# Drives of a selective scan: some moved to TensorE, as products with diagonals of B

## The diff under test

In blocks 1 to 7 (batch 0, all but its first block) TensorE makes the drives of steps 3, 5, 8, 10 and 13, and in blocks 24 to 31 (the last batch) those of steps 4, 8 and 13. To that end `du` is turned once a block (eight transposes, copied to SBUF by ScalarE), and for each such state ScalarE makes eight 128x128 diagonal matrices of `B[n]` once a batch; the drive is then eight matmuls of 128x128 by 128 columns, straight into `row`, and the scan reads it there with no multiplication on VectorE or GpSimd. GpSimd keeps steps 1, 6, 11 and 14 in these blocks. So in batch 0 GpSimd loses steps 3 and 8 and VectorE the multiplications of 5, 10 and 13; in the last batch GpSimd loses step 3, which VectorE takes, and VectorE loses 4, 8 and 13. The load of the dense weights `w_o`, whose place holds the diagonals of batch 0, moves from block 1 to block 8, and some pieces of other work move by a section.

```diff
+DIAGONALS_AT = {(0, 3): (0, 3), (0, 5): (0, 5), (0, 8): (0, 8), (0, 12): (0, 10), (0, 13): (0, 13),
+                (NBLK - NE - 1, 12): (B - 1, 4), (NBLK - NE, 2): (B - 1, 8), (NBLK - NE, 6): (B - 1, 13)}
...
 SPREAD_OUT = (((2, 3, 4, 4), (5, 6, 7, 8), (9, 10, 11, 12)), (6, 10, 14), (6, 10, 15))
 IN_ONE_GO = (((5,), (8,), (12,)), (7, 10, 14), (7, 10, 15))
+IN_TWOS = (((3, 3, 5, 5), (6, 6, 8, 8), (10, 10, 11, 11)), (6, 9, 13), (7, 10, 14))
 def front_plan(E):
+    if ON_PE[E] and len(HALVES[E]):
+        return IN_TWOS
     return SPREAD_OUT if E < LATE and E % NE < NE - 1 else IN_ONE_GO
...
-ON_POOL = [tuple(n for n in B_ROWS if n != 8 or len(HALVES[E]) > 1) for E in range(NBLK)]
+DIAGONALS = {0: (3, 5, 8, 10, 13), B - 1: (4, 8, 13)}
+ON_PE = [DIAGONALS.get(E // NE, ()) if E else () for E in range(NBLK)]
+POOL_ROWS = {0: (1, 6, 11, 14), B - 1: (1, 6, 11, 14)}
+ON_POOL = [POOL_ROWS[E // NE] if ON_PE[E] else tuple(n for n in B_ROWS if n != 8 or len(HALVES[E]) > 1) for E in range(NBLK)]
...
-                if E == 1 and m in range(3, 3 + NE):
+                if E == NE and m in range(3, 3 + NE):
+                    sp.wait_ge(b_ready, R_INDEX[K_STEPS[K_BEFORE[NE] - 1]] + 1)
                     sp.dma_start(w_o[:, m - 3, :], t_in["w_o"][:, m - 3, :]).then_inc(dense_in, 16)
...
+            def turn_du(E, h):
+                bank = du_bank(E, h)
...
+                if h == 0:
+                    pe.wait_ge(du_ready, E + 1)
+                for c in range(NE // 2):
+                    last = nc.tensor.transpose(bank[:, c * P:(c + 1) * P], du[:, E % 2, h * H + c * P:h * H + (c + 1) * P], ident[:, :])
+                last.then_inc(du_turned, 1)
...
+            def times_b(E, n):
+                b, q = E // NE, E * DS + n
+                pe.wait_ge(diagonal_ready, diagonals_before(b, n))
+                pe.wait_ge(duT_ready, 2 * T_BEFORE[E] + 2)
+                pe.wait_ge(scan_done, q - 1)
+                for c in range(NE):
+                    at = slice(c * P, (c + 1) * P)
+                    last = nc.tensor.matmul(row[n % 2][:, at], duT(E)[:, at], diagonal(b, n)[:, at], start=True, stop=True)
+                last.then_inc(b_ready, 1)
...
+                if (E, m + 1) in K_INDEX:
+                    times_b(E, m + 1)
...
+                if m == 15 and E + 1 < NBLK and ON_PE[E + 1]:
+                    turn_du(E + 1, 0)
+                    if E + 1 < NE:
+                        turn_du(E + 1, 1)
+                if m == 0 and E >= NE and ON_PE[E]:
+                    turn_du(E, 1)
...
+            def make_diagonal(b, n):
...
+                for c in range(NE):
+                    last = nc.scalar.activation(diagonal(b, n)[:, c * P:(c + 1) * P], ident[:, :], ACT.Copy, scale=bT[:, c, n:n + 1])
+                last.then_inc(diagonal_ready, 1)
+            def take_du(E, h):
+                act.wait_ge(du_turned, 2 * T_BEFORE[E] + h + 1)
+                if T_BEFORE[E]:
+                    act.wait_ge(b_ready, R_INDEX[K_STEPS[K_BEFORE[E] - 1]] + 1)
...
+                nc.scalar.activation(duT(E)[:, half(h)], du_bank(E, h)[:, :], ACT.Copy).then_inc(duT_ready, 1)
...
             def scan(E, n):
...
-                    dve.wait_ge(dve_drive, i + 1)
+                    if (E, n) in K_INDEX:
+                        dve.wait_ge(b_ready, i + 1)
+                    else:
+                        dve.wait_ge(dve_drive, D_INDEX[E, n] + 1)
                     factor, term = decay[:, i % DECAYS, :], row[n % 2][:, :]
```

More of the change, by code:

```diff
@@ L52, with gate_at, sizes_at @@
 IN_ONE_GO = (((5,), (8,), (12,)), (7, 10, 14), (7, 10, 15))
+IN_TWOS = (((3, 3, 5, 5), (6, 6, 8, 8), (10, 10, 11, 11)), (6, 9, 13), (7, 10, 14))
 def front_plan(E):
+    if ON_PE[E] and len(HALVES[E]):
+        return IN_TWOS
     return SPREAD_OUT if E < LATE and E % NE < NE - 1 else IN_ONE_GO
+def gate_at(E):
+    if E % NE == NE - 1 and E // NE + 1 < B:
+        return (5, 6) if E // NE + 1 in DIAGONALS else (4, 5)
+    return ((3, 4) if E < NE else (4, 5)) if ON_PE[E] else (2, 3)
+def sizes_at(E):
+    if E % NE == NE - 1 and E // NE + 1 < B:
+        return (7, 8) if E // NE + 1 in DIAGONALS else (6, 7)
+    return ((1, 2) if E < NE else (2, 3)) if ON_PE[E] else (0, 1)
 COMPLETE = [[U for U, h in (HALVES[E - 1][2:] if E else []) + HALVES[E][:2] if h == 1] for E in range(NBLK)]
 B_ROWS = (1, 3, 6, 8, 11, 14)
-ON_POOL = [tuple(n for n in B_ROWS if n != 8 or len(HALVES[E]) > 1) for E in range(NBLK)]
+DIAGONALS = {0: (3, 5, 8, 10, 13), B - 1: (4, 8, 13)}
+ON_PE = [DIAGONALS.get(E // NE, ()) if E else () for E in range(NBLK)]
+POOL_ROWS = {0: (1, 6, 11, 14), B - 1: (1, 6, 11, 14)}
+ON_POOL = [POOL_ROWS[E // NE] if ON_PE[E] else tuple(n for n in B_ROWS if n != 8 or len(HALVES[E]) > 1) for E in range(NBLK)]
 P_STEPS = [(E, n) for E in range(NBLK) for n in ON_POOL[E]]
-D_STEPS = [(E, n) for E in range(NBLK) for n in range(DS) if n not in ON_POOL[E]]
+K_STEPS = [(E, n) for E in range(NBLK) for n in ON_PE[E]]
+R_STEPS = [(E, n) for E in range(NBLK) for n in range(DS) if n not in ON_POOL[E]]
+D_STEPS = [s for s in R_STEPS if s not in K_STEPS]
 P_INDEX = {s: i for i, s in enumerate(P_STEPS)}
+K_INDEX = {s: i for i, s in enumerate(K_STEPS)}
+R_INDEX = {s: i for i, s in enumerate(R_STEPS)}
 D_INDEX = {s: i for i, s in enumerate(D_STEPS)}
 P_BEFORE = [sum(len(ON_POOL[e]) for e in range(E)) for E in range(NBLK + 1)]
-D_BEFORE = [DS * E - P_BEFORE[E] for E in range(NBLK + 1)]
-SPREAD = tuple(n for n in range(DS) if n not in ON_POOL[NBLK - 1])
+K_BEFORE = [sum(len(ON_PE[e]) for e in range(E)) for E in range(NBLK + 1)]
+R_BEFORE = [DS * E - P_BEFORE[E] for E in range(NBLK + 1)]
+D_BEFORE = [R_BEFORE[E] - K_BEFORE[E] for E in range(NBLK + 1)]
+T_BEFORE = [sum(bool(ON_PE[e]) for e in range(E)) for E in range(NBLK + 1)]
+SPREAD = tuple(n for n in range(DS) if any(s[1] == n for s in D_STEPS))
 Places = namedtuple("Places", "turned routed gates masks sums xnT")
@@ L114, in program @@
         a = sb("a", [P, NE, DS + 1])
+        bT = sb("bT", [P, NE, 2 * DS])
         sel = sb("sel", [96, len(SPREAD), P], BF16)
@@ L178, in program @@
         first_split = sem("first_split")
+        b_turned, bT_ready, diagonal_ready, du_turned, duT_ready = (sem(n) for n in (
+            "b_turned", "bT_ready", "diagonal_ready", "du_turned", "duT_ready"))
         dt_ready, v_copied, delta_ready, du_ready = (sem(n) for n in ("dt_ready", "v_copied", "delta_ready", "du_ready"))
@@ L213, in front_bank, with diagonal, duT, du_bank @@
         def front_bank(E, i):
-            return bank_a if front_plan(E) is SPREAD_OUT and i != 1 else bank_b
+            return bank_a if front_plan(E) is not IN_ONE_GO and i != 1 else bank_b
+        def diagonal(b, n):
+            if b == 0:
+                return w_o[:, DIAGONALS[0].index(n), :]
+            return (b_rows[:, 1, :], b_rows[:, 3, :], conv[:, 0, :])[DIAGONALS[b].index(n)]
+        def duT(E):
+            return w_o[:, len(DIAGONALS[0]), :] if E < NE else conv[:, 1, :]
+        def du_bank(E, h):
+            return bank_a if E < NE and h == 1 else bank_b
+        def diagonals_before(b, n):
+            return (DIAGONALS[b].index(n) + 1 if n is not None else 0) + (len(DIAGONALS[0]) if b else 0)
         block = stack.enter_context(nc.Block())
@@ L280, in load_b @@
                 sp.wait_ge(bc_out, 16 * (b + 1))
+                if (b * NE, B_ROWS[i]) not in P_INDEX:
+                    return
                 last = max([0] + [P_INDEX[s] + 1 for s in P_STEPS if s[0] < b * NE and s[1] == B_ROWS[i]])
@@ L482, in spread, with turn_b @@
                     last = nc.tensor.matmul(row[n % 2][:, half(h)], sel[:, SPREAD.index(n), :], parts[:, E // NE % 2, half(h)], start=True, stop=True)
+                last.then_inc(b_ready, 1)
+            def turn_b(b, bank):
+                if b == 0:
+                    take_bank_a()
+                else:
+                    take_bank_b()
+                pe.wait_ge(xd_copied, 2 * b + 2)
+                for c in range(NE):
+                    last = nc.tensor.transpose(bank[:, c * 2 * DS:(c + 1) * 2 * DS], xd[0:2 * DS, c * P:(c + 1) * P], ident[0:2 * DS, 0:2 * DS])
+                last.then_inc(b_turned, 1)
+                (freed_a if b == 0 else freed)[0] = bT_ready, 1 if b == 0 else 2
+            def turn_du(E, h):
+                bank = du_bank(E, h)
+                if bank is bank_a:
+                    take_bank_a()
+                else:
+                    take_bank_b()
+                if h == 0:
[3 more added lines that the diff above has]
+                last.then_inc(du_turned, 1)
+                (freed_a if bank is bank_a else freed)[0] = duT_ready, 2 * T_BEFORE[E] + h + 1
+            def times_b(E, n):
[6 more added lines that the diff above has]
+                    last = nc.tensor.matmul(row[n % 2][:, at], duT(E)[:, at], diagonal(b, n)[:, at], start=True, stop=True)
                 last.then_inc(b_ready, 1)
@@ L624, in section @@
```

(62 more changed lines are left out.)

## The computation

```python
B, L, DM = (4, 1024, 512)            # batches, steps in time, width of the context
DS, DI = (16, 1024)                  # states, channels
x = jnp.einsum('ed,bld->bel', in_proj_w, ctx)
u = jax.nn.silu(causal_conv_of_4_taps(x) + conv_b[None, :, None])
x_dbl = jnp.einsum('ke,bel->bkl', x_proj_w, u)          # 32 rows for delta, 16 of B, 16 of C
delta = jax.nn.softplus(jnp.einsum('er,brl->bel', dt_proj_w, dt_lo) + dt_proj_b[None, :, None])
# for each state n, in time:
#   state = state * exp(delta * A[:, n]) + (delta * u) * B[n]
#   y += state * C[n]
y = (y + D[None, :, None] * u) * silu(layernorm(x_in))
x = x_in + y.T
# then, on layernorm(x): a dense 1024x1024 layer and, of 8 low-rank experts, the two best by a router
x = x + dense(layernorm(x)) + fused_experts(layernorm(x))
```

## Where the time went without the edit

| what | value |
| --- | --- |
| median of 3 runs | 2049.84 us (2047.81 to 2057.35) |
| the profiled execution's own time, and its span | 2057.73 us, 2055.7 us |
| VectorE busy | 1789.9 us, 87% |
| GpSimd busy | 1729.5 us, 84% |
| TensorE busy (matmuls) | 1767.3 us, 86% |
| ScalarE busy | 1260.2 us, 61% |
| mean granted TensorE clock | 0.916 |

### One profiled run, no edit

How to read it: one execution, slowest core, us unless ns; L and a number is a source line. 1 busy time by engine, 2 the same in 40 slices (tenths; PEclk the granted TensorE clock), 3 DMA queues, 4 the chain that set the end, 5 groups by cost and what they waited for, 6 DMA issues and landing times.

```text
span 2055.7 us, 23677 instructions
## 1 busy us (share of the span) xinstructions
PE 1767.3 (86%) x7996; PEld 1083.9 (53%) x7996; DVE 1789.9 (87%) x1435; ACT 1260.2 (61%) x1704; POOL 1729.5 (84%) x772
## 2 busy tenths in 40 slices
PE   9777777777788889898998889898888888888999
PEld 4344444454455555555555555555555555554554
DVE  3699999999999999999999999998999999996111
ACT  3466666656666676666666776666666676673331
POOL 0399999999999989899999999999999999996200
PEclk9887787777789999999999999999999999999999
DMA  4658665687766666688766666687676666666200
GB/s 157 243 190 290 202 205 194 194 297 269 229 214 201 222 205 216 214 301 279 244 207 220 222 212 211 224 283 260 225 223 214 203 213 216 220 205 217 80 31 31
DMA packets 158984, 435.87 MB, mean 212 GB/s; under 512 B 14640, under 2 KB 47664, under 8 KB 158864
## 3 DMA queue, kind: packets, MB, share of 16 engines
q1 hardware_dynamic: 155408, 421.78, 60.3%
q0 software_dynamic: 3456, 12.58, 3.1%
HBM read 383.46 MB, written 50.86 MB: 211 GB/s over the span
## 4 chain that ended last, share of the span: by engine, by line
DVE 40%; PE 31%; issue 19%; ACT 4%; POOL 3%; DMA 1%; DVEq 0%; SPq 0%; POOLq 0%; ACTq 0%
DVE state L1123 21%; DVE row L1108 13%; PE bank_a L544 9%; PE y_ps L488 6%; DVE conv L1100 3%; PE bank_b L544 3%; PE row L566 2%; POOL prod L1264 2%; PE row L482 2%; PE bank_b L439 1%; ACT decay L840 1%; PE bank_a L555 1%; DVE yy L1130 1%; PE bank_b L448 1%; PE bank_b L458 1%
## 5 line engine op out<-in xcount | busy, mean ns | idle before, releaser
L1264 POOL TENSOR_TENSOR prod<-state,c_rows 128x1024 f32<-128x1024 f32 x512 | 1207.2, 2383 | 87.9 <-DVE state L1123 47.6
L1123 DVE TENSOR_TENSOR_SCAN state<-decay,row 128x1024 f32<-128x1024 f32 x334 | 763.2, 2285 | 8.1
L488 PEld LDWEIGHTS y_ps<-ident,prod 128*128 128x128 f32 x4096 | 512.9, 151 | 274.9 <-issue 189.8
L488 PE MATMUL y_ps<-ident,prod 128*128 128x128 f32 x4096 | 581.8, 291 | 31.8 <-POOL prod L1264 31.4
L1108 DVE TENSOR_TENSOR row<-du,row 128x1024 f32<-128x1024 f32 x334 | 404.3, 1211 | 36.6 <-PE row L482 36.2
L1257 POOL TENSOR_TENSOR drive_rows<-du,b_rows 128x1024 f32<-128x1024 f32 x178 | 424.3, 2384 | 5.5 <-DMA b_rows<-bc_d 5.5
L544 PE MATMUL bank_a<-w_o,xnT 128*128 128x512 f32 x816 | 395.2, 615 | 19.6 <-DVE x L1170 19.6
L840 ACT ACTIVATE row<-delta,a 128x1024 f32<-128x1024 f32 x178 | 199.0, 1118 | 346.7 <-DVE state L1123 346.1
L1123 DVE TENSOR_TENSOR_SCAN state<-row,drive_rows 128x1024 f32<-128x1024 f32 x178 | 405.0, 2275 | 5.5 <-POOL drive_rows L1257 4.8
L840 ACT ACTIVATE decay<-delta,a 128x1024 f32<-128x1024 f32 x334 | 374.2, 1135 | 0.1
L482 PE MATMUL row<-parts,sel 96*128 96x512 bf16 x668 | 223.7, 420 | 157.3 <-DVE state L1123 151.1
(11 more groups left out here) (138 smaller groups left out, 1595.3 us busy)
## 6 DMA issues: line engine op xcount, KB each, us to landing
c_rows<-bc_d SPq DMA_DIRECT2D x512, 512.0 KB, 4.5
xrow<-in_x SPq DMA_DIRECT2D x32, 512.0 KB, 5.1
skip<-u_d SPq DMA_DIRECT2D x32, 512.0 KB, 9.0
yy_d<-yy SPq DMA_DIRECT2D x32, 512.0 KB, 6.5
b_rows<-bc_d SPq DMA_DIRECT2D x24, 512.0 KB, 9.4
u_d<-conv SPq DMA_DIRECT2D x24, 512.0 KB, 5.4
ctx<-u_d SPq DMA_DIRECT2D x48, 256.0 KB, 6.6
x<-in_x SPq DMA_DIRECT2D x24, 512.0 KB, 5.6
```

The source lines that it names most:

```text
L488: last = nc.tensor.matmul(y_ps[:, i * P:(i + 1) * P], source[:, i * P:(i + 1) * P], ident[:, :], start=(first and i % (H // P) == 0), stop ...
L1123: nc.vector.tensor_tensor_scan(state[:, q % STATES, :], factor, term, 0.0, ALU.mult, ALU.add).then_inc(scan_done, 1)
L1264: nc.gpsimd.tensor_tensor(prod[:, q % PRODS, :], state[:, q % STATES, :], c_rows[:, q % RING, :], ALU.mult).then_inc(prod_ready, 1)
```

## Timing with the edit

Run time went down by 1.1%.

The kernel after takes 2030.59 us (median of 4 runs, 2029.23 to 2032.55), the kernel before, beside it, 2053.6 (2047.81 to 2061.97): a ratio of 0.9886 with an interval of 0.9846 to 0.9925, some 23 us less. The profiled execution took 2029.92 us with a span of 2028.1. Against 2014 (1997 to 2036) the way and the range hold, and the gain is about two thirds of the 36 us that the sum gave.

The account below looks back on a forecast made before the run. The prediction took VectorE and GpSimd to bound the kernel together where the change acts. From 2050 us it took 22 for batch 0 and 14 for the last batch, giving 2014 us, range 1997 to 2036.

Parts of the forecast that it names:

- the sum: Whole kernel: 2050 less 22 us for batch 0 and 14 us for the last batch gives 2014 us.
- batch 0, credited with 22 us: Batch 0: VectorE, losing three multiplications, stays the longer and gives 3.6 us at most; 3.2 credited, for seven blocks 22 us.
- VectorE and GpSimd bound the kernel together: Where the change acts: VectorE busy 53.44 and GpSimd 52.09 of 54 us in batch 0, so work taken from both shortens blocks.
- work taken from one alone would not: Where the change acts: relieving only VectorE or only GpSimd would not shorten a block.
- The last batch, credited with 14 us: Last batch: VectorE and GpSimd each lose about 2.4 us a block; 1.7 credited because of waits, for eight blocks 14 us.
- Diagonals on ScalarE cost little, as it is busy for 32 to 37 us of 53 to 54: ScalarE, both batches: making the diagonal matrices costs little, since it is busy only 32 to 37 us of 53 to 54.
- A drive of eight matmuls at 1.0 to 1.1 us: TensorE: one new drive estimated at 1.0 to 1.1 us, from rows for transposes, a spread and sixteen float32 matmuls.
- TensorE stays off the path: TensorE: gains 4.4 us a block in batch 0, 3.0 in the last; some 5 us stay free, except where order interferes.
- The named way to no gain: TensorE delivers drives late, 59 scans wait 0.6 us more, taking back 35 us; time near 2050; within 0.5% given 0.11.

## Afterwards

### Why the forecast was right in direction and its gain too large

The kernel fell from 2053.6 to 2030.6 us (ratio 0.9886, 0.9846 to 0.9925), a gain of 23 us where 36 were forecast; the time lies in the stated range. The main cause of the gain is the last batch: there each block gives up 2.4 us of VectorE's and of GpSimd's work, both of which filled it, and with the change there alone the kernel fell by 16.7 us. The term that was mis-sized is batch 0, credited with 22 us and worth 5.6. That the time still lies in the range owes something to its width of 39 us.

- **"VectorE and GpSimd bound the kernel together": right, but not that "work taken from one alone would not" shorten a block.** In the last batch with VectorE relieved but GpSimd's drive left in place (one run), GpSimd was busy for 50.90 of 50.90 us and for 52.90 of 52.90 in two blocks, while VectorE had 48.75. Blocks 24 to 29 took 51.6 us in the mean there, 52.7 with neither relieved (the change in batch 0 alone) and 50.9 with both, by one profile each: 1.1 us came with VectorE alone and a further 0.7 with GpSimd. GpSimd relieved alone was not tried. A busier TensorE without the relief (each row of B spread twice in the last batch) made the kernel slower, ratio 1.0027 (1.0009 to 1.0045), with blocks at full clock still at 53.6 to 54.0 us.

- **The last batch, credited with 14 us: right.** With the change in the last batch alone the ratio was 0.9914 (0.9885 to 0.9944). Per block it is 1.7 us or somewhat more, 422.0 to 408.2 over eight blocks against the shorter of two profiles without the change; against the longer, 430.5, it is 2.8. In that longer one three blocks at a granted clock of 0.94 took 1 us or more above those at 1.00, so the clock, at 1.00 in every block after the change, may have a part in the difference between the two; that was not separated. In a block of 51.0 us neither VectorE nor GpSimd is now busy throughout (49.47 and 49.63 us): in blocks 24 to 30 GpSimd waits 10.5 us for TensorE's adding up, 5.1 before.

- **Batch 0, credited with 22 us: mis-sized, it gave 5.6.** With the change in batch 0 alone the kernel took 2049.1 us beside 2054.7, a ratio of 0.9972 (0.9955 to 0.9989). Blocks 1 to 5 did give what was reckoned, or nearly: 262.4 us in the mean of the seven profiles with float32 drives and the diagonals as in the change (260.7 to 262.8) against 275.7 in the three without it (274.1, 275.8, 277.1), 2.7 us a block where 3.2 were credited. What took it back lies in four blocks around them.

- **Blocks 6 and 7 were counted like the others.** In the kernel before GpSimd makes five drives in these two and not six, because the code gives it the sixth only beside projections of the next batch, and these end in block 5. So in these two, other than the change is described for batch 0, GpSimd loses one drive (step 3) and VectorE four multiplications, and GpSimd was the longer before. In block 6 it was busy for 50.91 of 51.00 us (fifth time below) and VectorE for 49.74 (third); after the change, in the second line, for 48.17 and 45.17 of 53.00:

```profile
416.60:467.60 51.00, 41.05 (x187) 27.00 (x187) 49.74 (x29) 30.44 (x36) 50.91 (x23) 0.77 0.80 275
...
409.60:462.60 53.00, 43.18 (x264) 32.69 (x263) 45.17 (x25) 31.62 (x39) 48.17 (x22) 0.89 0.77 269
```

  GpSimd's one drive, 2.4 us, was the most that a block could gain, and waits took back more: the two became 1.9 and 1.2 us longer, and up to 3.6 and 1.9 in other profiles of these blocks. VectorE waited 17.0 us in the two, 4.0 before: 6.4 for GpSimd's drives, 5.3 for TensorE's and 4.1 for TensorE's spreads. In block 6 the cause was shown: the copy of the gate, moved a section later, stood behind a decay on ScalarE, TensorE waited 2.6 us for the bank and then ran four matmul instructions in 3.42 us and not 1.88. With the copy put first the block took 50.8 us and not 53.0, and that is less than the 52.1 that it took with its drives left as before (blocks 1 to 5 and the last batch changed): in block 6 the loss is the moved copy, not the drives. In block 7, 55.2 us and 54.0 with its drives left as before, the cause was not isolated.

- **The load of the dense weights in block 8 had no price in the sum; it costs some 2.7 us.** Its transfers made ScalarE wait 5.4 us for the row of the gate (1.8 before), and a convolution started late. With the same load five sections later (one run) ScalarE waited 1.0 and the block took 57.6 us and not 60.3.

- **"Diagonals on ScalarE cost little, as it is busy for 32 to 37 us of 53 to 54": wrong in block 0.** Profiles with the diagonals as placed in the change have block 0 at 59.0 us in the mean (58.0 to 60.0, eight profiles), the three without at 56.4 (55.6 to 57.5). One set of eight small copies takes 2.44 us, and one of them stood ahead of the start of a convolution for which VectorE waits in the same section. A share of busy time says nothing on order: right behind that convolution ScalarE was idle for 4.6 us. Moving this one set cured its wait and made another; with three sets spread over ScalarE's idle places and the other two moved to the block's end and into block 1, the block took 57.7.

- **"A drive of eight matmuls at 1.0 to 1.1 us": wrong by a factor of two.** The estimate went by two rows: eight transposes, which are eight instructions, and sixteen instructions of the router, taken for sixteen matmuls. The router has eight matmuls in the code: a float32 matmul stands in the trace as two. A drive takes 1.95 us at full clock, 3.62 at a granted clock of 0.50, and 0.61 when its operands are bfloat16. The Trainium skill says on the page "FP8 and Floating Point Precision", section "TensorE Precision Notes", that true float32 takes four passes through the array. The trace agrees that there is more than one, but shows two instructions and a time 3.2 times that of bfloat16 (1.95 over 0.61). Added up from single rows, a block of the last batch thus gains 5.7 us of TensorE's work (three drives and the turning of 1.04, less two spreads of 0.60) and not 3.0; its busy time rose by 4.4, from 43.61 to 47.98, and leaves 3 us of 51. For batch 0 the forecast's own terms leave under 3 us and not some 5 (54 less 43.55, 4.4 and the 3.2 credited); measured it was 7.2 (46.84 busy of 54), at the higher clock. The conclusion, that TensorE stays off the path, held in the last batch only as far as the drives go: scans waited 2.1 us for them in six blocks (25 to 30). In blocks 1 to 7 they waited 11.0 us in all. In both places each such drive follows a step whose drive VectorE makes, which leaves it some 3.5 us (a multiplication of 1.2 and a scan of 2.3), so the order alone does not explain the difference; the length of a drive does in part. Drives in bfloat16 took nearly all of that away in blocks 1 to 5 (5.7 to 0.2 us), but the five blocks fell by only 2.9 us, since VectorE's wait for GpSimd's drives rose from 1.3 to 3.8 us.

- **The named way to no gain** was that scans wait some 0.6 us more for each of 59 drives, 35 us. It happened at half of that in batch 0 (11.0 us over 35 drives, 0.3 each) and hardly in the last batch (2.1 us over 18 drives, 0.1 each).

What is left open: why the kernel with drives in bfloat16, quicker by 3.5 us in blocks 0 to 8, lost some 12 us behind them against the float32 drives and ended at 2037.3 us. Its granted clock in the last batch was 0.94 and that with float32 drives 1.00, but the same kernel with each of these matmuls done twice came to 2035.3 us (2030.2 to 2038.4), which does not decide it.

A version with TensorE's drives in blocks 1 to 5 and the last batch only, the weights loaded later and the diagonals spread out took 2023.0 us, ratio 0.9852 (0.9813 to 0.9891) to the kernel before.

### What to carry to other kernels

Where two engines bound a loop together, reckon per iteration and per engine, and check every iteration that differs (the last ones of a pipeline above all): a relief that gave 2.7 us in each of five blocks gave nothing in the two whose mix was another, and in one of them a copy put a section later cost more than the relief could give. Price what the change moves along (a load, a one-time table, a copy put a section later) in the section where it lands, by what stands behind it in that engine's order, not by the engine's share of busy time. Before taking the cost of one operation from a row of the trace, divide the row's count by the count in the code.

### What the runs showed of the hardware that was not expected

- A float32 matmul of 128x128 by 128 columns stands as two instructions, and eight of them take 1.95 us at a granted clock of 1.00, three times the 0.61 of bfloat16; eight float32 transposes are eight instructions and 1.04 us.
- Where TensorE had more work its granted clock was higher: in a stretch of batch 0 it rose from 0.78 to 0.92 with the change, and in the last batch from 0.87 to 1.00 in the blocks of before to 1.00 in every block. With nothing but each row of B spread twice the mean over the last batch rose from 0.95 to 0.99, and the kernel did not get faster.
- A gap of 2.6 us on TensorE in block 6 was followed by four matmul instructions in 3.42 us at a granted clock of 0.57; without the gap they took 1.96 at 1.00.
